# Attention with pooled row sums: one sum unit a head in place of two, a seventh accumulating transfer, and the unit two pairs later

## The chip, the cores and the metric

The kernel runs on one core of a Trainium2 chip. The metric is the device time of one execution in microseconds (us), as the median of several runs. The engines of the core run side by side and meet only at semaphores: PE (TensorE, matrix products), ACT (ScalarE, here the exponentials), DVE (VectorE, here the row maxima), POOL (GpSimd, here the additions), and the queues that issue DMA transfers, above all SP's (SyncE) and POOL's own.

## What is computed

One transformer block on x of shape (2, 2048, 512). Only the attention matters here:

```python
h = _layernorm(x, axis=-1) * (1 + ca) + sa
mixed = h @ Wqkv.T                       # q, k, v: 16 heads of 32 for each of 2 batches
attn = jnp.einsum('gqd,gkd->gqk', q, k) * norm
attn = jax.nn.softmax(attn, axis=-1)     # g = 32 (head, batch) pairs, 2048 x 2048 each
ctx = jnp.einsum('gqk,gkd->gqd', attn, v)
x = x + ga * (ctx @ Wproj.T + bproj)     # then a second norm and the feed-forward part
```

The softmax needs, for each query, the sum over the 2048 keys of its exponentials. The change is about how that sum is formed. The feed-forward part (a gated product, a Hadamard transform folded into the third weight, a down projection) follows and is not touched.

## The kernel before

The program has three blocks: projections to q, k, v; `attend` (from line 697), which is the attention; and `project_and_feed`. The code calls each of the 32 (head, batch) pairs a "head", numbered g = 0 to 31, so that `LAST` is 31.

**A head.** Its 2048 keys are 16 tiles `kt` of 128 keys. For each tile PE forms the scores of four chunks of 512 queries (L958, into `pexp`), ACT takes the exponentials (L1090, into `prob`), and PE multiplies them by the values (`weigh`, L967, into `pctx`). The tiles of `prob`, 128x2048 numbers or 1 MB each, live in a ring of 9. Beside that PE forms, a head ahead, the scores for the row maxima (L910, into the four banks of `pmax`), and DVE reduces them (L1143).

**Order on PE.** A head is 8 "pairs". A pair alternates 8 maxima products (M) with 8 score products, then comes a burst: `weigh` for two tiles of the pair before. The pairs are numbered 0 to 7 here, and the product n of a head (0 to 63) is in pair n // 8. After product 48 the maxima are transposed (`turn`, L915).

**Row sums.** The sum over the keys is formed in two steps. First the 16 tiles of `prob` are added up elementwise into row sums `gsum`: POOL adds some (L1223), and accumulating transfers from POOL's queue add the others (`carry`, L1236, DMA with add), each 1 MB from SBUF to SBUF. There are three buffers `group_sum(k, g)`. k=0 takes tiles 0 to 3 by POOL and 4, 10, 15 by transfer; k=1 takes 5, 6 by POOL and 8, 12, 14 by transfer; k=2 takes 7, 9, 11, 13 and is then added into k=1 by POOL (`merge`, L1253). POOL issues all of it in the order of `head(g)`. Second, PE sums over the 128 partitions: `unit(g, k)` (L983) multiplies `group_sum(k, g)` by a matrix of ones, four matrix products for each of k=0 and k=1, which accumulate in one bank of `pmax`. These products are in full fp32, and the trace shows two records for each, so one unit is 8 records and a head's two are 16.

**Where the unit stands.** `UNIT_AFTER = 31` puts both units of head g-1 at the start of the burst of pair 3 of head g. ACT then copies the bank (`read_sum`, L1105). From there a chain over SP's queue leads to the division of the context: `store_sum` (L846), `fetch_sum` (L851), `invert` on DVE (L1164), `spread_rec` (L856, L861), `divide` on DVE (L1170), `store_ctx` (L840).

**The last head** has no maxima ahead of it, and goes tile by tile. The units of head 30 stand in it after tile 7 (`LAST_UNITS_AT`). Its own row sums go directly to PE (L991). SP loads the context for the first tile of the next block (`first_cin`, L900) only when `store_ctx` of head 30 has landed.

**Buffers.** Each ring buffer of `prob` is written again 9 tiles later, and ACT then waits for whoever read it last: PE, POOL's add, or the transfer (`merged[i]`). `gsum` has two buffers for k=0, two for k=1 and one for k=2.

Of the kernel before, what the change touches and what calls it, by code (L numbers as in the profile page):

```python
# [11 lines left out]
ALU = mybir.AluOpType  # L12
# [12 lines left out]
TOK = TK * P  # L25
# [619 lines left out]
BUFS = (2, 2, 1)  # L645
# [5 lines left out]
CARRIED = (4, 8, 10, 12, 15, 14)  # L651
CARRY_TO = (0, 1, 0, 1, 0, 1)
MERGE_BEFORE = 5
UNITS = 2
ADDS = sum(len(g) - 1 for g in POOLED) + 1
TURN_AFTER, UNIT_AFTER = 48, 31
INVERT_AT = 36
LAST_POOLED = ((0, 1, 2), (4, 5, 6), (7, 9, 10))
LAST_CARRIED = 3
LAST_DIRECT = (8, 11, 12, 13, 14, 15)  # L660
LAST_UNITS_AT = 7
LAST_UNITS = len(LAST_DIRECT) + len(LAST_POOLED)
DIVIDE_AT = 8
LOAD_AT = 16
# [9 lines left out]
def adds_until(kt, pooled=POOLED):  # L674

    n = 0
    for g in pooled:
        for i, k in enumerate(g):
            n += i > 0
            if k == kt:  # L680
                return n + (i == 0)
    raise ValueError(kt)
# [14 lines left out]
def attend(nc, keep, scratch):  # L697
# [6 lines left out]
    OUTS = 16 * QJ  # L704
    OUT = 3
    LAST = HEADS - 1
    LAST_CARRY = [max([i for i, k in enumerate(CARRY_TO) if k == n], default=None) for n in range(UNITS)]
    LAST_BANK = (RING_ORDER.index("unit") + 1) % MR
    LAST_SPARE = [i for i in range(MR) if i not in (LAST_BANK, RING_ORDER.index("unit") % MR)]
    LAST_ER = ER + len(LAST_SPARE)  # L710
    with ExitStack() as ctx:
# [3 lines left out]
        def sem(name):  # L715
            return ctx.enter_context(nc.semaphore(name))
# [38 lines left out]
        last_added = sem("b_last_added")  # L755
        merged = [sem(f"b_merged{i}") for i in range(len(CARRIED))]
        add_done = sem("b_add_done")
        ctx_read = sem("b_ctx_read")
        sum_read = sem("b_sum_read")
        sum_out = sem("b_sum_out")  # L760
# [18 lines left out]
        def exists(g):  # L779

            return 0 <= g < HEADS
# [28 lines left out]
        def group_sum(k, g):  # L810

            return gsum[:, sum(BUFS[:k]) + g % BUFS[k], :]

        with nc.Block() as block:
# [91 lines left out]
            def _(pe):  # L906
# [64 lines left out]
                def unit(g, k):  # L971

                    if k == 0:
                        if exists(g + 2):
                            ring_free(g + 1, "unit")
                        else:
                            pe.wait_ge(m_split, 2 * HEADS)
                    if LAST_CARRY[k] is None:
                        pe.wait_ge(add_done, ADDS * g + adds_until(POOLED[k][-1]))
                    else:  # L980
                        pe.wait_ge(merged[LAST_CARRY[k]], 16 * (g + 1))
                    for j in range(QJ):
                        last = pe.matmul(pmax[j * HD:(j + 1) * HD, ring_bank("unit"), :], ones[:, :],  # L983
                                         group_sum(k, g)[:, j * TOK:(j + 1) * TOK], start=(k == 0),
                                         stop=(k == UNITS - 1))
                    last.then_inc(unit_done, 1)

# [217 lines left out]
            def _(pool):  # L1205
# [3 lines left out]
                def add(g, k, m):  # L1209

                    pooled = LAST_POOLED if is_last(g) else POOLED
                    kt = pooled[k][m]
                    exp_ready(g, kt)
                    if m == 1:
                        if k == UNITS:
                            pool.wait_ge(add_done, ADDS * g)
                        elif g >= BUFS[k]:
                            pool.wait_ge(unit_done, UNITS * (g - BUFS[k]) + k + 1)
                        a = prob_tile(g, pooled[k][0])
                    else:  # L1220
                        pool.wait_ge(add_done, ADDS * g + adds_until(kt, pooled) - 1)
                        a = group_sum(k, g)
                    pool.tensor_tensor(group_sum(k, g), a, prob_tile(g, kt), ALU.add).then_inc(add_done, 1)  # L1223

                def carry(g, i):
# [9 lines left out]
                        pool.wait_ge(add_done, ADDS * g + adds_until(POOLED[k][-1]))  # L1235
                    pool.dma_start(group_sum(k, g), prob_tile(g, kt), accum_op=ALU.add).then_inc(merged[i], 16)  # L1236

                def last_head():

                    add(LAST, 0, 1)  # L1240
                    add(LAST, 0, 2)
                    exp_ready(LAST, LAST_CARRIED)
                    pool.wait_ge(add_done, ADDS * LAST + 2)
                    pool.dma_start(group_sum(0, LAST), prob_tile(LAST, LAST_CARRIED), accum_op=ALU.add).then_inc(merged[0], 16)
                    for k in (1, 2):
                        add(LAST, k, 1)
                        add(LAST, k, 2)

                def merge(g):

                    pool.wait_ge(merged[MERGE_BEFORE - 2], 16 * (g + 1))
                    pool.wait_ge(add_done, ADDS * (g + 1) - 1)
                    pool.tensor_tensor(group_sum(1, g), group_sum(1, g), group_sum(UNITS, g), ALU.add).then_inc(add_done, 1)  # L1253

                def head(g):

                    for m in (1, 2, 3):
                        add(g, 0, m)
                    carry(g, 0)
                    add(g, 1, 1)  # L1260
                    carry(g, 1)
                    add(g, 2, 1)
                    carry(g, 2)
                    add(g, 2, 2)
                    carry(g, 3)
                    add(g, 2, 3)
                    carry(g, 4)
                    merge(g)
                    carry(g, 5)
# [629 lines left out]
```

## Time and profile before

| | us |
|---|---|
| median of 3 runs (range) | 3165.25 (3163.29 to 3165.86) |
| the profiled execution, its own time | 3162.82 |
| its span, first to last instruction | 3160.9 |
| one head in the steady part (pair 0 to pair 0) | 48.4 |
| PE busy | 3098.4 (98%) |
| DVE busy | 1874.6 |
| ACT busy | 1515.4 |
| POOL busy | 1417.3 |

How to read it: the attention takes about 1,500 us of the span, from some 430 us to 1961 us. POOL works in that part alone, so its 45% of the span are close to nine tenths of the attention. A matrix product overlaps with the next one, so PE reads as busy wherever products follow each other closely. The share of the DMA engines is a mean over 16, and a figure above 1 in a very short stretch comes from how packets are booked to it.

### The profile page before, as it was taken

The page shows a single profiled execution, that of the slowest core. Times are in us where ns is not written, and L with a number is a line of the kernel's source. Part 1 is how long each engine was busy: PE and PEld are TensorE (multiplying, and loading weights), DVE is VectorE, ACT ScalarE, POOL GpSimd, SP SyncE. Part 2 cuts the span into 40 slices and gives each one's busy share as a digit, 9 for nine tenths or more (in the row PEclk, how much of TensorE's full clock was granted, in tenths as well). Part 3 has the DMA queues.
Part 4 walks back from the last instruction along what each step waited for, and adds up shares of the span by engine and source line. Part 5 has one row for each costly group of instructions (what it writes and reads, how often), then busy time and mean ns, then how long its engine had stood idle before and what let it go on. Part 6 is the DMA issues. An engine that isn't in the chain of part 4 may idle for free. (4 is left out here: it accounts for less than half of the span.)

```text
span 3160.9 us, 41483 instructions
## 1 busy us (share of the span) xinstructions
PE 3098.4 (98%) x15564; PEld 2109.7 (67%) x15564; DVE 1874.6 (59%) x3184; ACT 1515.4 (48%) x2852; POOL 1417.3 (45%) x487
## 2 busy tenths in 40 slices
PE   6999799999999999999999999999999999999998
PEld 5877555555555555555555554778888888888887
DVE  4444498888888888888888883653323323223232
ACT  3333156766666666667667666453222222222221
POOL 2222058888888888888888886000000000000000
PEclk8999789999999999999999999999999999999999
DMA  6665638888888888888888876662212112121111
GB/s 235 193 193 167 170 74 174 181 177 182 182 180 179 180 184 181 175 186 182 176 182 183 182 156 165 240 229 90 83 34 74 44 61 74 31 73 58 48 58 34
DMA packets 148776, 446.40 MB, mean 141 GB/s; under 512 B 26849, under 2 KB 44513, under 8 KB 113378
## 3 DMA queue, kind: packets, MB, share of 16 engines
q0 software_dynamic: 28592, 204.48, 32.0%
q1 hardware_dynamic: 118930, 239.25, 25.5%
q8 instruction: 127, 2.08, 0.3%
q14 instruction: 71, 0.58, 0.1%
q10 hardware_dynamic: 1056, 0.00, 0.0%
HBM read 166.85 MB, written 80.21 MB: 78 GB/s over the span
## 5 line engine op out<-in xcount | busy, mean ns | idle before, releaser
L1143 DVE TENSOR_REDUCE mxp<-pmax 128x1 f32<-128x512 f32 x2048 | 1251.1, 680 | 254.9 <-PE pmax L910 254.9
L1090 ACT ACTIVATE prob<-pexp 128x512 f32<-128x512 f32 x2023 | 1020.5, 627 | 433.2 <-PE pexp L958 430.7
L910 PE MATMUL pmax<-kst,qst 96*128 96x512 f32 x2048 | 857.1, 426 | 18.5 <-DMA v<-v_scratch 16.0
L958 PE MATMUL pexp<-qst,kst 98*128 98x512 f32 x2023 | 804.6, 400 | 0.6 <-ACT prob L1090 0.6
L51 PE MATMUL pproj<-h2f,w 128*128 128x512 f32 x3072 | 717.4, 389 | 0.0
L51 PEld LDWEIGHTS pproj<-h2f,w 128*128 128x128 f32 x3072 | 576.5, 188 | 119.6
L910 PEld LDWEIGHTS pmax<-kst,qst 96*128 96x128 f32 x2048 | 397.1, 194 | 320.2 <-DVE mxp L1143 166.0
L1223 POOL TENSOR_TENSOR gsum<-gsum,prob 128x2048 f32<-128x2048 f32 x127 | 583.3, 4593 | 36.1 <-ACT prob L1090 23.7
L1223 POOL TENSOR_TENSOR gsum<-prob 128x2048 f32<-128x2048 f32 x96 | 458.6, 4777 | 87.3 <-ACT prob L1090 87.3
L967 PE MATMUL pctx<-prob,v 128*32 128x512 f32 x4096 | 493.4, 598 | 0.0
L958 PEld LDWEIGHTS pexp<-qst,kst 98*128 98x128 f32 x2023 | 381.4, 189 | 124.5 <-ACT prob L1090 12.4
L1760 DVE TENSOR_TENSOR hid<-sil,pproj 128x512 f32<-128x512 f32 x128 | 88.1, 688 | 630.6 <-PE pproj L51 629.0
L51 PE MATMUL pturn<-w,gs 128*128 128x512 f32 x1536 | 370.3, 390 | 0.0
L51 PEld LDWEIGHTS pturn<-w,gs 128*128 128x128 f32 x1536 | 287.3, 188 | 59.2
L1642 ACT ACTIVATE sil<-pproj 128x512 f32<-128x512 f32 x128 | 76.7, 599 | 438.7 <-PE pproj L51 438.7
L967 PEld LDWEIGHTS pctx<-prob,v 128*32 128x32 f32 x4096 | 109.2, 109 | 238.9 <-ACT prob L1090 130.1
L1648 ACT ACTIVATE gs<-hid 128x512 fp32r<-128x512 f32 x128 | 80.9, 632 | 322.5 <-DVE hid L1760 322.5
L1236 POOL DMA_DIRECT2D gsum<-prob x186 | 160.6, 863 | 137.3 <-ACT prob L1090 127.3
L51 PE MATMUL ps_qkv<-ht,wqk 128*128 128x512 f32 x768 | 185.3, 401 | 8.7 <-DVE ht L574 8.7
L51 PEld LDWEIGHTS ps_qkv<-ht,wqk 128*128 128x128 f32 x768 | 144.9, 190 | 45.0 <-issue 10.9
L1253 POOL TENSOR_TENSOR gsum<-gsum 128x2048 f32<-128x2048 f32 x31 | 150.7, 4861 | 1.2 <-DMA gsum<-prob 1.1
L1764 DVE TENSOR_TENSOR gs<-hid,gs 128x512 fp32r<-128x512 f32 x128 | 88.6, 692 | 79.9 <-ACT gs L1648 79.9
(125 smaller groups left out, 1554.2 us busy)
## 6 DMA issues: line engine op xcount, KB each, us to landing
gsum<-prob POOLq DMA_DIRECT2D x187, 1024.0 KB, 7.5
w<-w_scratch SPq DMA_DIRECT2D x128, 256.0 KB, 2.6
qst<-q_scratch SPq DMA_DIRECT2D x96, 256.0 KB, 4.5
kst<-k_scratch SPq DMA_DIRECT2D x96, 256.0 KB, 6.2
q_scratch<-obq SPq DMA_DIRECT2D x32, 512.0 KB, 5.0
k_scratch<-obq SPq DMA_DIRECT2D x32, 512.0 KB, 3.7
xin<-in_L_attn_query_dram SPq DMA_DIRECT2D x8, 1024.0 KB, 8.9
v_scratch<-vst SPq DMA_DIRECT2D x8, 1024.0 KB, 5.7
```

Source lines behind the costliest of these rows:

```text
L51: last = pe.matmul(out, stationary(a, c), moving(b, c), start=start and i == 0, stop=stop and i == n - 1)
L910: pe.matmul(pmax[:, bank, :], qst[0:KR, slot, qt * P:(qt + 1) * P], kst[0:KR, slot, kc * TOK:(kc + 1) * TOK], start=True, stop=True).then_ ...
L958: pe.matmul(score_bank(g, n), kst[:, slot_of(g), kt * P:(kt + 1) * P], qst[:, slot_of(g), j * TOK:(j + 1) * TOK], start=True, stop=True).t ...
L967: last = pe.matmul(pctx[j * HD:(j + 1) * HD, :], v[:, slot_of(g), kt, :], prob_tile(g, kt)[:, j * TOK:(j + 1) * TOK], start=(kt == 0), sto ...
L1090: act.activation(prob_tile(g, kt)[:, j * TOK:(j + 1) * TOK], score_bank(g, n), ACT.Exp, scale=SCALE).then_inc(exp_done, 1)
L1143: dve.tensor_reduce(mxp[:, par, u // QJ, u % QJ:u % QJ + 1], pmax[:, bank, :], X, ALU.max).then_inc(mx_done, 1)
L1223: pool.tensor_tensor(group_sum(k, g), a, prob_tile(g, kt), ALU.add).then_inc(add_done, 1)
L1236: pool.dma_start(group_sum(k, g), prob_tile(g, kt), accum_op=ALU.add).then_inc(merged[i], 16)
L1253: pool.tensor_tensor(group_sum(1, g), group_sum(1, g), group_sum(UNITS, g), ALU.add).then_inc(add_done, 1)
L1648: act.activation(gs[:, h % 2, HI, :], hid[:, :], ACT.Copy).then_inc(g_hi, 1)
L1760: dve.tensor_tensor(hid[:, :], sil[:, :], pl[:, h % 2, :], ALU.mult).then_inc(prod, 1)
L1764: dve.tensor_tensor(gs[:, h % 2, LO, :], hid[:, :], gs[:, h % 2, HI, :], ALU.subtract).then_inc(g_lo, 1)
```

## The change

`UNITS` becomes 1 and a name `FINAL = 1` stands for the buffer that PE sums. A new function `join(g)` on POOL waits until the last transfer into k=0 (`merged[4]`) and the last into k=1 (`merged[5]`) have landed, and issues a seventh transfer for the head, which adds `group_sum(0, g)` into `group_sum(1, g)`. It signals `joined`. `head(g)` calls `join(g - 1)` behind its first addition. PE waits for `joined` and multiplies one buffer instead of two. `UNIT_AFTER` goes from 31 to 47, `LAST_UNITS_AT` from 7 to 9. The buffer k=0 is freed by `joined`.

```diff
-UNITS = 2
+UNITS = 1
+FINAL = 1
-TURN_AFTER, UNIT_AFTER = 48, 31
+TURN_AFTER, UNIT_AFTER = 48, 47
-LAST_UNITS_AT = 7
+LAST_UNITS_AT = 9
...
-                    if LAST_CARRY[k] is None:
-                        pe.wait_ge(add_done, ADDS * g + adds_until(POOLED[k][-1]))
-                    else:
-                        pe.wait_ge(merged[LAST_CARRY[k]], 16 * (g + 1))
+                    pe.wait_ge(joined, 16 * (g + 1))
                     for j in range(QJ):
                         last = pe.matmul(pmax[j * HD:(j + 1) * HD, ring_bank("unit"), :], ones[:, :],
-                                         group_sum(k, g)[:, j * TOK:(j + 1) * TOK], start=(k == 0),
+                                         group_sum(FINAL, g)[:, j * TOK:(j + 1) * TOK], start=(k == 0),
                                          stop=(k == UNITS - 1))
...
-                        if k == UNITS:
+                        if k == 2:
                             pool.wait_ge(add_done, ADDS * g)
+                        elif g >= BUFS[k] and k == FINAL:
+                            pool.wait_ge(unit_done, UNITS * (g - BUFS[k] + 1))
                         elif g >= BUFS[k]:
-                            pool.wait_ge(unit_done, UNITS * (g - BUFS[k]) + k + 1)
+                            pool.wait_ge(joined, 16 * (g - BUFS[k] + 1))
...
+                def join(g):
+
+                    pool.wait_ge(merged[4], 16 * (g + 1))
+                    pool.wait_ge(merged[5], 16 * (g + 1))
+                    pool.dma_start(group_sum(FINAL, g), group_sum(0, g), accum_op=ALU.add).then_inc(joined, 16)
+
                 def last_head():
 
                     add(LAST, 0, 1)
+                    join(LAST - 1)
                     add(LAST, 0, 2)
...
                 def head(g):
 
-                    for m in (1, 2, 3):
-                        add(g, 0, m)
+                    add(g, 0, 1)
+                    if exists(g - 1):
+                        join(g - 1)
+                    add(g, 0, 2)
+                    add(g, 0, 3)
                     carry(g, 0)
```

On PE, a steady head, the burst of pair 3 before the change (L958 scores, L910 maxima, L967 `weigh`, L983 the two units):

```order
396 L958 MATMUL pexp<-qst,kst 128x512
397 L910 MATMUL pmax<-kst,qst 128x512
398 L958 MATMUL pexp<-qst,kst 128x512
399 L983 MATMUL pmax<-gsum,ones 32x512 x8
400 L967 MATMUL pctx<-prob,v 32x512 x8
```

and the burst of pair 5 of the same head after it (L959, L911, L968 and L981 are the same four lines, L916 is `turn`):

```order
430 L959 MATMUL pexp<-qst,kst 128x512
431 L911 MATMUL pmax<-kst,qst 128x512
432 L959 MATMUL pexp<-qst,kst 128x512
433 L981 MATMUL pmax<-gsum,ones 32x512 x4
434 L968 MATMUL pctx<-prob,v 32x512 x8
435 L911 MATMUL pmax<-kst,qst 128x512
436 L916 MATMUL pmax<-ident,mx 16x128
```

The burst of pair 3 has lost its 8 products of sums, and that of pair 5, just ahead of `turn`, has gained 4.

On POOL, from the end of one head into the next, after the change (L1260 is `merge`, L1236 `carry`, L1242 `join`, L1223 the additions):

```order
64 L1260 TENSOR_TENSOR gsum<-gsum 128x2048 [waits b_add_done,b_merged3]
65 L1236 DMA gsum<-prob 128x2048 [waits b_add_done,b_exp_done]
66 L1223 TENSOR_TENSOR gsum<-prob 128x2048 [waits b_joined,b_exp_done]
67 L1242 DMA gsum<-gsum 128x2048 [waits b_merged5,b_merged4]
68 L1223 TENSOR_TENSOR gsum<-gsum,prob 128x2048 [waits b_add_done,b_exp_done] x2
69 L1236 DMA gsum<-prob 128x2048 [waits b_add_done,b_exp_done]
```

The transfer of L1242, with its wait for the two that ran before it, now stands between the first and the second addition of every head.

On PE in the last head, where the units of head 30 are (L991 and L989 are the last head's own sums), before:

```order
4328 L967 MATMUL pctx<-prob,v 32x512 x4
4329 L983 MATMUL pmax<-gsum,ones 32x512 x8
4330 L958 MATMUL pexp<-qst,kst 128x512
```

and after:

```order
4335 L968 MATMUL pctx<-prob,v 32x512 x4
4336 L989 MATMUL pmax<-prob,ones 32x512 x4
4337 L981 MATMUL pmax<-gsum,ones 32x512 x4
4338 L959 MATMUL pexp<-qst,kst 128x512 x3
```

The unit of head 30 has moved two tiles down, behind the `weigh` and the sum of tile 8.

## Rows read from the trace of the kernel before

**Rows 1.** The page: busy us, share and instructions of each engine

```profile
PE 3098.4 (98%) x15564; PEld 2109.7 (67%) x15564; DVE 1874.6 (59%) x3184; ACT 1515.4 (48%) x2852; POOL 1417.3 (45%) x487
```

**Rows 2.** Windows: length, busy PE, PEld, DVE, ACT, POOL, clock, DMA share, GB/s

```profile
1003.40:1009.22 5.82, 5.82 (x36) 3.37 (x33) 5.09 (x9) 4.62 (x9) 5.68 (x3) 1.00 0.92 183
...
1015.01:1022.54 7.53, 7.53 (x52) 3.89 (x48) 4.88 (x8) 4.63 (x9) 6.98 (x3) 1.00 0.76 177
...
1034.12:1040.21 6.09, 6.09 (x37) 3.23 (x33) 5.34 (x10) 4.03 (x8) 5.58 (x3) 1.00 1.00 199
...
997.60:1046.00 48.40, 48.40 (x277) 27.28 (x273) 40.39 (x69) 33.41 (x66) 41.86 (x15) 1.00 0.86 181
```

**Rows 3.** Lines: the units over the whole span

```profile
L983 PE MATMUL pmax<-gsum,ones 128*32 128x512 f32 x496 | 59.6, 598 | 0.0
```

**Rows 4.** Timeline of POOL through that head: start, us, instruction, idle before it

```profile
997.59 4.90 POOL L1253 TENSOR_TENSOR gsum<-gsum 128x2048 f32<-128x2048 f32 x1
1003.03 0.86 POOL L1236 DMA_DIRECT2D gsum<-prob  x1 [0.55 <-POOL gsum L1253]
1003.64 4.91 POOL L1223 TENSOR_TENSOR gsum<-prob 128x2048 f32<-128x2048 f32 x1
1008.70 9.31 POOL L1223 TENSOR_TENSOR gsum<-gsum,prob 128x2048 f32<-128x2048 f32 x2
1018.56 0.86 POOL L1236 DMA_DIRECT2D gsum<-prob  x1 [0.55 <-ACT prob L1090]
1019.16 4.85 POOL L1223 TENSOR_TENSOR gsum<-prob 128x2048 f32<-128x2048 f32 x1
1025.76 0.86 POOL L1236 DMA_DIRECT2D gsum<-prob  x1 [1.74 <-ACT prob L1090]
1032.04 0.87 POOL L1236 DMA_DIRECT2D gsum<-prob  x1
1037.86 0.83 POOL L1236 DMA_DIRECT2D gsum<-prob  x1
```

**Rows 5.** Line L1236: landing of all 186 transfers, min/median/max

```profile
DMA to landing us min/median/max: 6.9/7.5/9.3
```

**Rows 6.** Windows: one accumulating transfer alone; the loads of a head

```profile
1020.10:1024.80 4.70, 4.70 (x34) 2.38 (x27) 2.06 (x4) 2.00 (x4) 3.92 (x1) 1.00 0.99 200
1008.40:1018.20 9.80, 9.80 (x58) 5.94 (x47) 7.95 (x14) 6.35 (x13) 9.32 (x3) 1.00 0.96 228
```

**Rows 7.** The page: POOL's DMA queue, share of 16 engines' span

```profile
q0 software_dynamic: 28592, 204.48, 32.0%
```

**Rows 8.** Timeline of PE and ACT, last head: units, reading of the sum

```profile
1934.20 1.90 PE L983 MATMUL pmax<-gsum,ones 128*32 128x512 f32 x16
1941.13 0.96 PE L958 MATMUL pexp<-qst,kst 98*128 98x512 f32 x3
1936.23 0.60 ACT L1105 ACTIVATE sumo<-pmax 128x512 f32<-128x512 f32 x1 [1.35 <-PE pmax L983]
```

**Rows 9.** Timeline of SP, DVE, ACT and PE behind it, to the next block

```profile
1936.85 0.54 SPq L846 DMA_DIRECT2D sum_scratch<-sumo  x1
1942.43 0.25 DVE L1164 RECIPROCAL recc<-sumc 128x16 f32<-128x16 f32 x1 [13.69 <-DMA sumc<-sum_scratch]
1951.90 1.89 DVE L1170 TENSOR_TENSOR ctxo<-ctxo,recb 128x512 f32<-128x512 f32 x1 [9.22 <-DMA recb<-rec_scratch]
1956.85 0.38 SPq L900 DMA_DIRECT2D cin<-ctx_scratch  x1
1961.83 2.19 ACT L1134 ACTIVATE cs<-cin 128x512 fp32r<-128x512 f32 x4 [4.84 <-DMA cin<-ctx_scratch]
1965.54 4.58 PE L51 MATMUL pproj<-wp,cs 128*128 128x512 f32 x12 [3.88 <-PEq L814]
```

**Rows 10.** Timeline of POOL in the last head: last transfer of head 30, last addition

```profile
1922.71 0.86 POOL L1236 DMA_DIRECT2D gsum<-prob  x1 [0.55 <-ACT prob L1090]
1948.65 4.60 POOL L1223 TENSOR_TENSOR gsum<-gsum,prob 128x2048 f32<-128x2048 f32 x1
```

More of the change, by code:

```diff
@@ L706, in attend @@
     LAST = HEADS - 1
-    LAST_CARRY = [max([i for i, k in enumerate(CARRY_TO) if k == n], default=None) for n in range(UNITS)]
     LAST_BANK = (RING_ORDER.index("unit") + 1) % MR
@@ L757, in attend @@
         add_done = sem("b_add_done")
+        joined = sem("b_joined")
         ctx_read = sem("b_ctx_read")
@@ L1252, in merge @@
                     pool.wait_ge(add_done, ADDS * (g + 1) - 1)
-                    pool.tensor_tensor(group_sum(1, g), group_sum(1, g), group_sum(UNITS, g), ALU.add).then_inc(add_done, 1)
+                    pool.tensor_tensor(group_sum(FINAL, g), group_sum(FINAL, g), group_sum(2, g), ALU.add).then_inc(add_done, 1)
                 def head(g):
-                    for m in (1, 2, 3):
-                        add(g, 0, m)
+                    add(g, 0, 1)
[3 more added lines that the diff above has]
+                    add(g, 0, 3)
                     carry(g, 0)
```

## Prediction

> **What bounds the kernel now.** The page comes first: PE is busy for 98% of the span, no other engine for more than 59% [rows 1]. Since the products overlap, such a figure doesn't prove that PE sets the pace, so the pairs of one steady head come next, in the windows [rows 2]. The head there runs from 997.60 to 1046.00, 48.40 us. An ordinary pair (pair 1, from 1003.40) takes 5.82 us. Pair 3, from 1015.01, has the two units in its burst and takes 7.53 us; its PE records are 16 more (x52 against x36). Pair 6, with the transposition of the maxima, takes 6.09 us. In all of them DVE is busy for 4.9 to 5.3 us and ACT for 4.0 to 4.6, both less than the pair. So a pair is as long as its list on PE, and the units stand on the path that sets the end.
>
> Third, what feeds the units. POOL is busy 41.86 us of the head [rows 2] and so idle for 6.54; its order through the head is in its timeline [rows 4]. An accumulating transfer takes 6.9 to 9.3 us from issue to landing, 7.5 in the median [rows 5]. The DMA engines are busy 0.86 of the head [rows 2]. Last, the chain behind the units of head 30, which leads into the next block [rows 8, 9].
>
> **The change part by part.**
>
> *Half the unit's products go.* Pair 3 is 7.53 - 5.82 = 1.71 us longer than pair 1 for two units, and pair 1 even has DVE's division in it (5.09 us of DVE against 4.88). I take 1.72, that is 0.86 us a unit. The whole program has 496 records of them [rows 3], 16 for each of 31 heads. Thirty of these heads have their unit inside a steady head (heads 1 to 30 carry the units of 0 to 29), so 30 x 0.86 = 25.8 us leave PE's path. The head gets 48.40 - 0.86 = 47.54 us long. What is late next: nothing that the windows show, since DVE then has 40.39 and ACT 33.41 us of work in 47.54 [rows 2].
>
> By the Trainium skill ("Perfetto Trace Analysis", Identifying the Most-Contended Engine) matmul busy time is a poor sign of how near TensorE is to its limit, and the busy share of weight loads a better one; weight loads are busy 27.28 of 48.40 us here [rows 2], 56%. Read strictly, PE would have room and the units would cost nothing. The difference between pair 1 and pair 3 speaks against that reading, and it is priced below as rival 4.
>
> *The unit moves from pair 3 to pair 5.* The remaining 0.86 us is in another burst, at the same price. Its bank must be free (the maxima product four ring places earlier must be reduced), which stands the same way as before, one burst before pair 6 in place of pair 4. The burst gives DVE its time to catch up, and pair 6, in which DVE has its two extra operations and is busiest (5.34 us), gets the longer one ahead of it. Nothing or a gain of up to 0.2 us a head; I take nothing. ACT's reading of the sum moves along, and SP's `store_sum` with it. That one is queued ahead of SP's `max_row`, which must land before the next head starts. The burst of `weigh` has 16 records, like two units, so some 1.8 us: it starts near 1034.12 - 1.8 = 1032.3 before, and near 1030.5 with two units gone ahead of it. One unit of 0.86 at its start, then ACT's reading of 0.6 (as in [rows 8]), ends by 1032.5. The maxima are split only after pair 6 has begun, at 1034.12 - 0.86 = 1033.3, so `max_row` waits for nothing new. Zero.
>
> *POOL gets a wait and an issue.* The last transfer of head g-1 is issued at 1003.03 [rows 4], lands some 7.5 us later [rows 5], at 1010.5. POOL ends its first addition of head g at 1008.55 (1003.64 + 4.91). `join` so makes it wait for 2.0 us and then issue for 0.86. Queued behind it on POOL are the second and third addition, the transfer of tile 4, and all the rest of the head. They come 2.9 us later at first. POOL's idle time was 6.54; take off 0.86 for the shorter head, 2.0 and 0.86, and 2.8 remain. It lies at the later transfers, where POOL waited for ACT (1.74 us ahead of the one at 1025.76), so POOL has caught up near 1032. Cost zero, and the cover is 2.8 us a head. If it is exceeded, it's still some while until PE feels it: the tightest user is ACT, which writes tile 7 in the buffer whose last reader is the transfer issued at 1003.03. That is the second half of pair 3, about 1015.01 + 5.8 / 2 = 1017.9, against a landing at 1010.5: 7.4 us.
>
> *A seventh transfer.* It starts near 1010.6, beside the loads of q, k and v, in a stretch where the DMA engines are busy at 0.96 [rows 6]. A single accumulating transfer alone is 4.70 x 0.99 = 4.7 us of all 16 engines [rows 6]. From the queue's total, 0.320 x 3160.9 = 1011 us [rows 7] over 195 MB-sized transfers (187 sums, 8 of the weights, by 204.48 MB) gives 5.2. The head had 0.86 x 48.40 = 41.6 us of DMA work, and gets 46.3 to 46.8 in 47.54. That is 97% to 98%: full, but it goes in. Together with the loads the join may need twice its 7.5 us, landing by 1025; PE wants it at 1030.5. Later transfers follow at 5.5 to 7 us from each other, as now. Cost zero at the lower bound. At the upper one, with 9.3 us landings, the join's landing moves but 5 us of cover remain.
>
> *The last head.* This is where the move costs. Before, the two units of head 30 start at 1934.20 and ACT reads at 1936.23 [rows 8], 2.03 later. Now the unit stands behind tile 8's products, which end at 1941.13 [rows 8]. As the two units are no longer ahead of these, that is 1941.13 - 1.72 = 1939.4. One unit less makes the reading 2.03 - 0.86 = 1.17 later: 1940.6. That is 1940.6 - 1936.2 = 4.4 us later. Behind it hangs the whole chain [rows 9]: sum stored from 1936.85, inverted at 1942.43, division at 1951.90, context loaded from 1956.85, ACT at 1961.83, first product of the next block at 1965.54. Every link waits for the one before it (DVE idle 9.22 us for `recb`, ACT 4.84 for `cin`, PE for the block), so the 4.4 us come through whole. Bounds: 3.5, if the slow link behind the load of x gets faster, and 7, if the join lands late. For that: the last transfer of head 30 is issued at 1922.71 [rows 10], lands at 1930.2, the join lands at 1937.8, and PE is there at 1939.4, so 1.6 us of cover; with two landings of 9.3 PE would wait 2 us. POOL's last addition of the program, ending at 1953.25 [rows 10], moves by 2.7 to 1956 and stays ahead of PE's use.
>
> **Sum.** 25.8 - 4.4 = 21.4 us. The span goes from 3160.9 to 3139.5, the profiled execution from 3162.82 to 3141.4. The median of the runs is 2.4 above the profiled one, so the forecast for the median is 3165.25 - 21.4 = 3143.9 us, 0.68% faster.
>
> **The rivals.**
>
> 1. *The change as forecast, but the seventh transfer and the wait take part of it back.* POOL's cover of 2.8 us is used up if the landings lengthen to about 10 us, because join's wait grows by as much; each us beyond costs 30 us. The DMA share of 97% speaks for it, the spacing of the present transfers against. With half the head's gain lost: 12.9 us, 3157; I let it reach from 3148 to 3160.
>
> 2. *The DMA engines become the bound, slower than before.* The loads of a head are 9.8 x 0.96 = 9.4 us of work [rows 6]. If an accumulating transfer really occupies the engines for as long as the closest two issues are apart, 1037.86 - 1032.04 = 5.8 us [rows 4], a head has 7 x 5.8 + 9.4 = 50.0 us of DMA work, POOL falls behind without end, and the ring of `prob` passes that on to ACT and PE: (50.0 - 48.4) x 30 + 4.4 = +52, 3218 us. It decides from (47.54 - 9.4) / 7 = 5.45 us a transfer; slower than today from 5.6. For it: full stretches at 0.96 to 1.00. Against: the 4.7 us of the lone transfer and the 5.2 of the queue.
>
> By the Trainium skill ("Collectives: The Full Stack", The bandwidth ceiling) an add in the DMA path needs two source reads, which doubles the read traffic for each byte delivered. The 200 GB/s of the lone transfer against 228 in the stretch with loads [rows 6] agree with a dearer transfer, though not with one of double cost.
>
> 3. *A smaller loss at the tail.* If the chain in the last head has slack that I don't see, the 4.4 us vanish: 3139.5.
>
> 4. *No change.* PE's list gets shorter but the pace is set by something else (the room that the weight loads show). Then only the tail is left, up to +4: 3165 to 3169. Against it: pair 3 against pair 1.
>
> **How the numbers follow.** Forecast (3139 to 3148, with the bounds of the tail and 0.8 to 0.9 a unit) 0.70, of which rival 3 has 0.04. Rival 1 0.14, rival 2 0.09, rival 4 0.07. The range of 8 in 10 takes the forecast's own and most of rival 1: 3139 to 3158. About 0.2%, 6 us, is what a measurement of this kernel can tell from no change. Faster by more (below 3158.9): 0.70 + 0.13 = 0.83. Within: the rest of rival 1 and rival 4, 0.08. Slower: 0.09.
>
> **What the profile after would show.** The units' records at 248 in place of 496. Pair 3 near 5.8 us, pair 5 near 6.65, a head 47.5. POOL waits some 2 us for a transfer ahead of `join` in each head, and no wait of PE or ACT on a transfer appears. DMA share of the head 0.97. In the last head ACT reads the sum 4.4 us later relative to the head's start, and the first product of the next block starts near 1944 (1965.5 - 21.4). I am wrong if ACT waits for a transfer in steady heads, if heads stay at 48.4, or if POOL never waits for ACT any more.

## The result, and the profile after

| | before | after |
|---|---|---|
| median of 4 runs (range), us | 3164.98 (3163.29 to 3165.86) | 3198.76 (3194.51 to 3199.72) |
| the profiled execution, its own time | 3162.82 | 3197.84 |
| its span | 3160.9 | 3196.1 |
| 30 intervals between heads, mean | 48.29 | 49.14 |

An interval runs from ACT's reading of the context in one head to that in the next. The ratio is 1.0105, 95% interval 1.0087 to 1.0122: the change makes the kernel 1% **slower**, where 0.68% faster was forecast. It misses the forecast by 54.9 us, and the range by 40.8.

The page after, its first rows (busy us, share, instructions of each engine; then the DMA share in tenths in 40 slices, and POOL's DMA queue: packets, MB, share of 16 engines):

```profile
PE 3104.3 (97%) x15316; PEld 2099.4 (66%) x15316; DVE 1918.6 (60%) x3184; ACT 1523.6 (48%) x2852; POOL 1446.2 (45%) x518
...
DMA  6665549999999999999999987672212112121111
...
q0 software_dynamic: 33056, 236.99, 36.7%
```

Against [rows 1], PE has 248 records fewer, which is the half of 496 that was forecast [rows 3], and still is busy for 5.9 us more. DVE is busy for 44.0 us more, with the same number of instructions. POOL has 31 instructions more.

Two groups of the page's costliest instructions (busy us, mean ns of one | idle time before it, and what ended it):

```profile
L911 PE MATMUL pmax<-kst,qst 96*128 96x512 f32 x2048 | 868.6, 431 | 41.0 <-DVE mxp L1141 24.9
...
L1260 POOL TENSOR_TENSOR gsum<-gsum 128x2048 f32<-128x2048 f32 x31 | 142.2, 4589 | 48.6 <-DMA gsum<-prob 48.6
```

The first of them in the kernel before:

```profile
L910 PE MATMUL pmax<-kst,qst 96*128 96x512 f32 x2048 | 857.1, 426 | 18.5 <-DMA v<-v_scratch 16.0 <-DVE mxp L1143 2.5
```

Two more, for the steady part from 560 to 1900 us, where 27 divisions (L1168) and 27 joins (L1242) have records, and then the divisions (L1170) of the kernel before in the same stretch:

```profile
L1168 DVE TENSOR_TENSOR ctxo<-ctxo,recb 128x512 f32<-128x512 f32 x27 | 67.0, 2483 | 0.0
L1242 POOL DMA_DIRECT2D gsum<-gsum x27 | 23.2, 861 | 77.0 <-DMA gsum<-prob 77.0
```

```profile
L1170 DVE TENSOR_TENSOR ctxo<-ctxo,recb 128x512 f32<-128x512 f32 x28 | 19.1, 683 | 0.0
```

PE now waits for DVE: of its idle time ahead of the maxima products 24.9 us end with DVE's reductions, 2.5 before. A division takes 2.48 us in the mean; before, 28 of them took 0.68 each. POOL waits for transfers at two places: 2.9 us a head ahead of the join, 1.6 ahead of the merge, where it hardly waited before.

**One head of POOL.** Its timeline (start, us, instruction, idle before it) from one merge to the next:

```profile
1007.14 4.58 POOL L1260 TENSOR_TENSOR gsum<-gsum 128x2048 f32<-128x2048 f32 x1 [1.56 <-DMA gsum<-prob]
1012.27 0.86 POOL L1236 DMA_DIRECT2D gsum<-prob  x1 [0.55 <-ACT prob L1088]
1012.88 4.88 POOL L1223 TENSOR_TENSOR gsum<-prob 128x2048 f32<-128x2048 f32 x1
1020.74 0.86 POOL L1242 DMA_DIRECT2D gsum<-gsum  x1 [2.99 <-DMA gsum<-prob]
1021.35 9.60 POOL L1223 TENSOR_TENSOR gsum<-gsum,prob 128x2048 f32<-128x2048 f32 x2
1031.49 0.86 POOL L1236 DMA_DIRECT2D gsum<-prob  x1 [0.55 <-ACT prob L1088]
...
1047.80 1.43 POOL L1236 DMA_DIRECT2D gsum<-prob  x1
...
1055.64 4.58 POOL L1260 TENSOR_TENSOR gsum<-gsum 128x2048 f32<-128x2048 f32 x1 [0.97 <-DMA gsum<-prob]
```

From merge to merge it is 48.50 us, and in none of it does POOL wait for ACT in earnest. The 0.55 that is put down to ACT stands wherever a transfer had to wait for the addition just ahead of it, and [rows 4] has it with the merge named in its place. The waits for ACT of [rows 4] (1.74 us at one transfer) are gone. So POOL runs as fast as it can, and that is slower than PE's list of 47.54 us.

**Where PE loses it.** DVE and PE in that head:

```profile
1009.38 2.90 DVE L1168 TENSOR_TENSOR ctxo<-ctxo,recb 128x512 f32<-128x512 f32 x1
...
1012.93 0.50 PE L911 MATMUL pmax<-kst,qst 96*128 96x512 f32 x1 [0.96 <-DVE mxp L1141]
```

The division of the kernel before, in the same place of its head:

```profile
1002.93 0.68 DVE L1170 TENSOR_TENSOR ctxo<-ctxo,recb 128x512 f32<-128x512 f32 x1
```

The division starts while POOL's late merge is running (to 1011.72) and ends 0.56 us behind it, so it takes 2.90 us, not 0.68. In the kernel before, the merge ended at 1002.49 and the division ran from 1002.93 to 1003.61, in the gap ahead of POOL's next addition at 1003.64. It is so all along: of the 28 divisions in steady heads of the changed kernel, 24 end 0.55 to 0.56 us behind the end of a merge, whatever they then take (1.35 to 4.72 us), and the other four, which start about when the merge ends or later, take 0.68. Now the reductions come late, and PE waits 0.96 us for a bank of maxima. In another head it is more: the merge ends at 616.13, the division takes 3.24 us, and PE waits longer.

```profile
617.35 0.50 PE L911 MATMUL pmax<-kst,qst 96*128 96x512 f32 x1 [1.30 <-DVE mxp L1141]
...
620.32 2.85 PE L968 MATMUL pctx<-prob,v 128*32 128x512 f32 x16
```

```profile
618.00:620.00 2.00, 2.00 (x7) 1.07 (x6) 2.00 (x4) 1.53 (x3) 2.00 (x1) 0.71 0.98 197
620.00:622.00 2.00, 2.00 (x9) 0.40 (x12) 1.48 (x3) 0.77 (x2) 2.00 (x1) 0.50 1.24 254
622.00:624.00 2.00, 2.00 (x16) 0.96 (x9) 0.36 (x1) 0.05 (x1) 0.13 (x1) 0.94 0.87 209
```

Behind the 1.30 us of waiting the granted clock (the third number from the end of each window) falls to 0.50, that is 1.2 GHz in place of 2.4, for some 3.4 us over the three windows, and a burst of `weigh` takes 2.85 us in place of 1.92. That head is 51.05 us long. Before, the clock is 1.00 in all of the steady attention. Over the whole run the head intervals read 47.57, 47.51, 47.67, 51.05, 47.73, 51.63, 48.85, 49.19, and so on: the first three are as forecast, then the loss begins. The first division stands only in the third of them, and takes 1.35 us. POOL falls behind from the start: its first four merges begin 47.97, 48.64 and 49.50 us apart, while PE's heads take 47.5 to 47.7.

**The account.** The thirty intervals sum to 1474.1 us, before to 1448.6: 25.4 more. The part from the last of these readings to the first product of the next block is 54.96 us, before it was 45.89: 9.1 more. With 0.4 ahead of the first head that is 34.9, and the span has grown by 35.2.

**What a late division costs, and what the clock adds.** The clock fell in ten of the 29 steady heads, and these are 50.8 to 53.7 us long; in the other 19 it stayed at 1.00, and they are 47.4 to 49.7 long, the longer the longer their division: 47.5 us with one of 0.68, 48.9 with one of 2.61, 49.2 with one of 3.02, 49.7 with one of 3.50. Three heads in which the clock fell had divisions of 3.23 to 3.25 us and took 50.8 to 51.1. So a fall costs some 1.5 us, an estimate from these heads, and the falls together (one was twice as long) about a third of the 50.7 us that the 29 heads take beyond 47.54 each; the rest is the blocked division.

### The profile page after: what moved, and what is told of

It is laid out like the page before. It is cut to its first block and busy times, and to the rows that moved or that the text cites. A ratio compares the mean times of both kernels' runs of the same rounds, so it can differ in the third digit from the quotient of the medians.

```text
span 3196.1 us, 41049 instructions
## 1 busy us (share of the span) xinstructions
PE 3104.3 (97%) x15316; PEld 2099.4 (66%) x15316; DVE 1918.6 (60%) x3184; ACT 1523.6 (48%) x2852; POOL 1446.2 (45%) x518
## 3 DMA queue, kind: packets, MB, share of 16 engines
q1 hardware_dynamic: 118930, 239.25, 25.4%
## 5 line engine op out<-in xcount | busy, mean ns | idle before, releaser
L911 PE MATMUL pmax<-kst,qst 96*128 96x512 f32 x2048 | 868.6, 431 | 41.0 <-DVE mxp L1141 24.9
L959 PE MATMUL pexp<-qst,kst 98*128 98x512 f32 x2023 | 809.1, 402 | 0.6 <-ACT prob L1088 0.6
L911 PEld LDWEIGHTS pmax<-kst,qst 96*128 96x128 f32 x2048 | 397.9, 194 | 367.9 <-DVE mxp L1141 230.7
L1223 POOL TENSOR_TENSOR gsum<-gsum,prob 128x2048 f32<-128x2048 f32 x127 | 629.9, 4960 | 5.6 <-ACT prob L1088 0.7
L968 PE MATMUL pctx<-prob,v 128*32 128x512 f32 x4096 | 504.6, 610 | 0.0
L1223 POOL TENSOR_TENSOR gsum<-prob 128x2048 f32<-128x2048 f32 x96 | 466.7, 4862 | 61.3 <-ACT prob L1088 61.3
L959 PEld LDWEIGHTS pexp<-qst,kst 98*128 98x128 f32 x2023 | 383.9, 190 | 122.3 <-ACT prob L1088 12.5
L968 PEld LDWEIGHTS pctx<-prob,v 128*32 128x32 f32 x4096 | 110.8, 111 | 249.8 <-ACT prob L1088 133.4
L1236 POOL DMA_DIRECT2D gsum<-prob x186 | 199.0, 1070 | 62.6 <-ACT prob L1088 42.3
L1260 POOL TENSOR_TENSOR gsum<-gsum 128x2048 f32<-128x2048 f32 x31 | 142.2, 4589 | 48.6 <-DMA gsum<-prob 48.6
```

What stands on the lines that cost most here:

```text
L911: pe.matmul(pmax[:, bank, :], qst[0:KR, slot, qt * P:(qt + 1) * P], kst[0:KR, slot, kc * TOK:(kc + 1) * TOK], start=True, stop=True).then_ ...
L959: pe.matmul(score_bank(g, n), kst[:, slot_of(g), kt * P:(kt + 1) * P], qst[:, slot_of(g), j * TOK:(j + 1) * TOK], start=True, stop=True).t ...
L968: last = pe.matmul(pctx[j * HD:(j + 1) * HD, :], v[:, slot_of(g), kt, :], prob_tile(g, kt)[:, j * TOK:(j + 1) * TOK], start=(kt == 0), sto ...
L1260: pool.tensor_tensor(group_sum(FINAL, g), group_sum(FINAL, g), group_sum(2, g), ALU.add).then_inc(add_done, 1)
```

## The experiments

Two theories stood at the start, A and B. **A**: the division. DVE's division is blocked while POOL's addition runs, and this alone holds PE. **B**: the DMA engines. Seven transfers and the loads fill them. **C** was formed after the first four runs: POOL's own round (its work, the fixed gaps behind additions, and its waits for transfers) is longer than PE's head. All runs were timed against the kernel before (3163.8 to 3164.2 us beside them).

**The units' price, without the seventh transfer.** PE multiplies the second buffer alone, nothing is joined, so the first buffer's part of the sum is left out (the join in the last head goes too, and the copy of the sum adds 1; both are not shown in the cut):

```diff
-                    pe.wait_ge(joined, 16 * (g + 1))
+                    pe.wait_ge(merged[4], 16 * (g + 1))
+                    pe.wait_ge(merged[5], 16 * (g + 1))
...
-                            pool.wait_ge(joined, 16 * (g - BUFS[k] + 1))
+                            pool.wait_ge(merged[4], 16 * (g - BUFS[k] + 1))
...
-                    if exists(g - 1):
-                        join(g - 1)
```

> The changed kernel without the seventh transfer: PE waits for the last transfers into both buffers and sums buffer 1 alone; POOL neither waits nor issues behind its first addition. Left out: the part of the row sum in buffer 0 (1 is added to each sum in its place). The division is as in the changed kernel. Both theories: 3140 to 3146 us, heads of 47.5 us, the division back at 0.68 us. If it stays above 3160, the shorter and later unit itself costs, and neither theory holds.

Measured: 3139.85 us, ratio 0.9926 (0.9910 to 0.9943). All heads take 47.5 us, the division 0.73. So half of the units' products are worth what was forecast, and the whole loss sits in what the join brings.

**The join's wait without its DMA work.** The seventh transfer moves 128 of 2048 columns:

```diff
-                    pool.dma_start(group_sum(FINAL, g), group_sum(0, g), accum_op=ALU.add)...
+                    pool.dma_start(group_sum(FINAL, g)[:, 0:128], group_sum(0, g)[:, 0:128], accum_op=ALU.add)...
```

> The changed kernel with the seventh transfer cut to 128 of 2048 columns; POOL's wait and issue stay. Left out: the part of the row sum in buffer 0 for the other columns (1 is added to each sum). This keeps POOL's wait of 2 to 3 us and takes the DMA work away. If the fullness of the DMA engines makes the merge late: POOL waits about 2 us at the join, then catches up, the merge waits under 0.5 us for its transfer, the division takes 0.7 us, 3141 to 3150 us. If POOL's own wait is enough to make the merge late: the division stays above 2 us and the time above 3180.

Measured: 3198.2 us, ratio 1.0109 (1.0092 to 1.0126), the time of the changed kernel. Its lines from 560 to 1900 us:

```profile
L1260 POOL TENSOR_TENSOR gsum<-gsum 128x2048 f32<-128x2048 f32 x28 | 128.2, 4578 | 45.3 <-DMA gsum<-prob 45.3
L1168 DVE TENSOR_TENSOR ctxo<-ctxo,recb 128x512 f32<-128x512 f32 x27 | 65.3, 2420 | 0.0
L1242 POOL DMA_DIRECT2D gsum<-gsum x27 | 23.2, 861 | 78.2 <-DMA gsum<-prob 78.2
```

The waits and the long divisions are the same with 15/16 of the seventh transfer gone. In this kernel theory B is out: the work of the transfer costs nothing, POOL's wait and issue cost it all, 58 us against the run above.

**Theory A: no division.** A write of one column stands in its place:

```diff
-                    dve.tensor_tensor(ctxo[:, g % OUT, :], ctxo[:, g % OUT, :], recb[:, :], ALU.mult)...
+                    dve.memset(ctxo[:, g % OUT, 0:1], 1.0)...
```

> The changed kernel, but DVE's division of the context (two inputs from SBUF) is replaced by writing one column with a constant; the semaphores stay. Left out: the normalisation of 31 of the 32 heads. Theory A (the division waits behind POOL's merge, DVE then holds up PE, and PE's clock falls): every steady head is 47.5 us long, no stretch of the attention at the lower clock, 3142 to 3150 us. Theory B (the DMA engines or POOL are the bound, the ring of exponentials passes it on): the heads stay at about 49 us on the mean, 3185 us or more.

Measured: 3283.02 us, ratio 1.0374 (1.0357 to 1.0392). Theory A fell, and most instructively: with the division gone the kernel is 84 us slower still. Its first four heads take 47.5 to 47.6 us, the fifth takes 55.3, and the others to the last steady one 48.3 to 57.3. Its POOL and ACT, and windows, in one later head:

```profile
1037.53 0.86 POOL L1236 DMA_DIRECT2D gsum<-prob  x1 [0.55 <-POOL gsum L1260]
1038.14 4.87 POOL L1223 TENSOR_TENSOR gsum<-prob 128x2048 f32<-128x2048 f32 x1
1050.52 0.86 POOL L1242 DMA_DIRECT2D gsum<-gsum  x1 [7.52 <-DMA gsum<-prob]
```

```profile
1050.06 2.08 ACT L1088 ACTIVATE prob<-pexp 128x512 f32<-128x512 f32 x4 [4.10 <-DMA gsum<-prob]
```

```profile
1046.00:1050.00 4.00, 0.81 (x4) 0.38 (x2) 2.46 (x5) 0.00 (x0) 0.00 (x0) 1.00 0.97 221
1050.00:1054.00 4.00, 3.29 (x14) 0.89 (x17) 0.00 (x0) 2.08 (x4) 3.48 (x2) 0.50 0.79 183
```

Nothing holds PE to POOL's pace here until POOL is so late that its last transfer runs beside the loads of q, k and v. Then it lands 12.5 us after its issue (7.9 in the head shown of the changed kernel), the join waits 7.5, ACT waits 4.10 for a buffer of `prob`, PE stands still and its clock halves. So the blocked division was not the cause of the loss. It was the place where POOL's lag reached PE first, and it held PE back before a dearer place was reached.

**The division elsewhere.** Everything is computed.

```diff
-DIVIDE_AT = 8
+DIVIDE_AT = 18
```

> The changed kernel with DIVIDE_AT = 18 in place of 8: the whole computation, only DVE's division comes ten reductions later, where POOL sits in its wait for the join. Theory A: the division meets no addition in most heads and takes about 0.7 us, heads of 47.5 to 48 us, 3145 to 3160 us. Theory B: no change from 3198.

Measured: 3243.98 us, ratio 1.0268 (1.0244 to 1.0291), with joins that wait 130.8 us over 26 and divisions of 2.27 us. Worse than the changed kernel by 45 us: the division is as long at its new place, and the join waits longer (5.0 us against 2.9 in the steady part).

**Theory C: the join one addition later.** Everything is computed; only the join's wait has another addition ahead of it.

```diff
                     add(g, 0, 1)
+                    add(g, 0, 2)
                     if exists(g - 1):
                         join(g - 1)
-                    add(g, 0, 2)
                     add(g, 0, 3)
```

> The whole computation; join stands behind POOL's second addition instead of its first, one addition (4.7 us) later. Theory C, formed after the first four runs: POOL's own round is the bound. With the join behind the first addition it is 48.5 to 49.1 us, of which 3.0 are the wait for the last transfer; without that wait it is some 45.5 us, less than PE's 47.54. So: no wait at the join, heads of 47.5 us, division 0.7 us, 3139 to 3146 us. Theory B (the DMA work of the seventh transfer): it stays above 3180 us, as the transfer is the same.

Measured: **3143.61 us, ratio 0.9936 (0.9920 to 0.9953)**, faster than both kernels, and within 0.3 us of the forecast for the change. So close a fit is in part luck: in its profile the heads gave 0.6 us more than forecast and the tail cost 0.7 less, while 1.0 us came in ahead of the first head. Its POOL, and its windows (a pair without a unit, the pair with it, the pair with the transposition, a head):

```profile
999.85 4.59 POOL L1223 TENSOR_TENSOR gsum<-gsum,prob 128x2048 f32<-128x2048 f32 x1
1004.39 0.84 POOL L1242 DMA_DIRECT2D gsum<-gsum  x1
...
1029.65 4.58 POOL L1223 TENSOR_TENSOR gsum<-gsum,prob 128x2048 f32<-128x2048 f32 x1 [0.90 <-ACT prob L1088]
1035.84 0.87 POOL L1236 DMA_DIRECT2D gsum<-prob  x1 [1.61 <-ACT prob L1088]
```

```profile
1012.04:1017.97 5.93, 5.93 (x33) 3.35 (x33) 4.98 (x9) 4.13 (x8) 5.38 (x3) 1.00 1.06 220
1017.97:1024.65 6.68, 6.68 (x42) 3.64 (x41) 5.10 (x9) 4.62 (x9) 6.57 (x3) 1.00 1.05 227
1024.65:1030.74 6.09, 6.09 (x34) 3.23 (x34) 5.34 (x10) 4.03 (x8) 4.77 (x3) 1.00 1.05 222
1006.25:1053.80 47.55, 47.55 (x265) 26.90 (x265) 40.39 (x69) 33.50 (x66) 42.73 (x16) 1.00 0.95 205
```

The join finds its transfers landed and doesn't wait, POOL waits for ACT again, and a head takes 47.55 us with seven full transfers and the DMA engines at 0.95. The seventh lands 11.3 us after its issue and nobody minds.

**Two additions later.** The join stands directly ahead of the transfer of tile 4.

```diff
                     add(g, 0, 1)
-                    if exists(g - 1):
-                        join(g - 1)
                     add(g, 0, 2)
                     add(g, 0, 3)
+                    if exists(g - 1):
+                        join(g - 1)
                     carry(g, 0)
```

> The whole computation; join behind the third addition, just ahead of the transfer of tile 4. The seventh transfer then starts when the loads of the head have ended, but the six others come close behind. Theory C: 3139 to 3146 us, as with the join behind the second. Theory B: above 3180 us. If it is slower than the run with the join behind the second addition, the sum for PE has come too late, and PE waits for joined.

Measured: 3198.64 us, ratio 1.0109 (1.0092 to 1.0126). Theory C's forecast missed, and theory B's held. The two transfers stand 0.6 us apart:

```profile
1008.83 4.57 POOL L1260 TENSOR_TENSOR gsum<-gsum 128x2048 f32<-128x2048 f32 x1 [2.59 <-DMA gsum<-prob]
...
1028.88 0.82 POOL L1242 DMA_DIRECT2D gsum<-gsum  x1
1029.47 1.10 POOL L1236 DMA_DIRECT2D gsum<-prob  x1
```

```profile
DMA to landing us min/median/max: 6.9/10.1/13.8
```

The others now land in 10.1 us in the median (7.9 in the changed kernel), the merge waits 74.6 us over 28 for them, and the divisions take 2.12 us in the mean. One more run tells whether that is the transfer's work or the place in POOL's order:

```diff
-                    pool.dma_start(group_sum(FINAL, g), group_sum(0, g), accum_op=ALU.add)...
+                    pool.dma_start(group_sum(FINAL, g)[:, 0:128], group_sum(0, g)[:, 0:128], accum_op=ALU.add)...
...
                     add(g, 0, 3)
                     if exists(g - 1):
                         join(g - 1)
```

> The join behind the third addition, as in the run that came out at 3198.6 us, with its transfer cut from 2048 to 128 columns (the second row sum's remaining columns miss the first row sum; the copy of the sum adds a constant to keep it positive). POOL's order and its waits on semaphores are the same, only the DMA work beside tile 4's transfer is gone. If it was the join's work close ahead of tile 4's transfer that made the later ones land late (10.1 us in the median), they now land in 7 to 8.5, the heads take 47.5 us and the time is 3139 to 3145 us. If it is the place in POOL's order (the issue between the additions and the carry), the time stays at 3190 to 3200 us.

Measured: 3144.02 us, ratio 0.9939 (0.9922 to 0.9955), landings back at 7.6, the merge's wait at 0.4 us in all. So here it is the transfer's work, close ahead of another. Theory B holds at this place and not at the changed kernel's: what counts is the spacing of the transfers, not their sum.

**Theory C, tried from the other side: less work for POOL.** The join in the changed kernel's own place, all seven transfers whole, but the addition behind the join only half as wide:

```diff
-                    pool.tensor_tensor(group_sum(k, g), a, prob_tile(g, kt), ALU.add).then_inc(add_done, 1)
+                    n = QJ * TOK // 2 if k == 0 and m == 2 and not is_last(g) else QJ * TOK
+                    pool.tensor_tensor(group_sum(k, g)[:, 0:n], a[:, 0:n], prob_tile(g, kt)[:, 0:n], ALU.add).then_inc(add_done, 1)
```

> The changed kernel with the join in its own place and all seven transfers whole; the second addition of each head into k=0 (the one behind the join) covers 1024 of the 2048 columns, so that half of tile 2 is missing from the sum. POOL gets some 2.3 us shorter a head, PE, ACT, DVE and the DMA work are left alone. Theory C (POOL's own round of 48.5 to 49.1 us, its waits for transfers included, is longer than PE's 47.54): the round becomes 46.2 to 46.8 us, shorter than PE's, so every head takes 47.5 us, the division stays near 0.7 us, and the time is 3140 to 3146 us. Rival, the DMA work (seven transfers and the loads fill the engines): nothing of it is taken away, so the time stays at 3190 to 3200 us, with the division at 2 us and more.

Measured: 3143.28 us, ratio 0.9939 (0.9923 to 0.9956). POOL in it:

```profile
1035.08 0.86 POOL L1237 DMA_DIRECT2D gsum<-prob  x1 [1.61 <-ACT prob L1088]
...
1048.63 0.86 POOL L1243 DMA_DIRECT2D gsum<-gsum  x1 [1.99 <-DMA gsum<-prob]
1049.24 7.40 POOL L1224 TENSOR_TENSOR gsum<-gsum,prob 128x1024 f32<-128x1024 f32 x2
```

```profile
L1243 POOL DMA_DIRECT2D gsum<-gsum x28 | 24.1, 861 | 71.7 <-DMA gsum<-prob 71.7
```

The join still waits, 2.0 us in this head and 2.6 in the mean. A round that was 1.0 to 1.6 us too long for PE's head and is now some 2.2 us shorter (two additions in 7.40 us, not 9.60) takes the whole loss away. This is the closest test of theory C, since neither the DMA work nor PE, ACT or DVE was touched.

**The wait in the kernel before.** The two waits of the join, without its transfer, behind the first addition:

```diff
                     add(g, 0, 1)
+                    if exists(g - 1):
+                        pool.wait_ge(merged[4], 16 * g)
+                        pool.wait_ge(merged[5], 16 * g)
                     add(g, 0, 2)
                     add(g, 0, 3)
```

> The kernel before, with both units and no seventh transfer; POOL only waits, behind its first addition, until the last two transfers of the head before have landed. Theory C: POOL's round becomes 48.49 less the issue of 0.6, 47.9 us, still below this kernel's head of 48.40, so 3162 to 3172 us. If a wait at that place costs by itself, whatever the length of the head: above 3180 us.

Measured: 3166.23 us over 10 runs, ratio 1.0009 (0.9999 to 1.0018), no difference at the level of 0.2%. POOL waits 56.7 us over 28, 2.0 a head:

```profile
L1223 POOL TENSOR_TENSOR gsum<-gsum,prob 128x2048 f32<-128x2048 f32 x110 | 514.1, 4673 | 80.4 <-DMA gsum<-prob 56.7 <-ACT prob L1090 19.5
```

In a head of 48.4 us, and without the issue of 0.86, the wait fits. It doesn't in one of 47.54 with the issue.

**The blocked division by itself.** The kernel before, with the division put into one of POOL's additions in every head.

```diff
-DIVIDE_AT = 8
+DIVIDE_AT = 12
```

> The kernel before with DIVIDE_AT = 12 in place of 8, the whole computation. DVE's division then falls into POOL's first addition instead of the gap behind the merge. If a division (two inputs from SBUF) waits until POOL's addition has ended: it takes 2.5 to 3 us in every steady head, PE then waits 1 to 2 us for DVE in it, its clock falls for some microseconds, heads of 49.5 to 51.5 us, 3195 to 3260 us. If the two don't disturb each other: 0.7 us and 3163 to 3167 us.

Measured: 3207.7 us, ratio 1.0137 (1.0120 to 1.0153):

```profile
1118.24 4.90 POOL L1223 TENSOR_TENSOR gsum<-prob 128x2048 f32<-128x2048 f32 x1
```

```profile
1120.95 2.75 DVE L1170 TENSOR_TENSOR ctxo<-ctxo,recb 128x512 f32<-128x512 f32 x1
```

The addition ends at 1123.14, the division at 1123.70. It takes 2.8 us in the mean, and the heads with a division are 49.8 to 50.1 us long (one 51.2), 1.5 more than before. The clock didn't fall in any of them. PE waits only some 0.5 us a head for DVE in them; behind that wait it goes on at DVE's pace, and its busy time is 3127.0 us where the kernel before has 3098.4.

## Why the prediction was wrong

**The step that failed** is "POOL gets a wait and an issue", with its "POOL's idle time was 6.54; take off 0.86 for the shorter head, 2.0 and 0.86, and 2.8 remain". The subtraction takes all idle time for cover. It wasn't.

- Some 0.55 us stand between an addition and a transfer that waits for it. The head shown has three of them without any wait for ACT, 1.65 us, and no faster ACT would take them away.
- The join's wait was put at 2.0 us, from a landing of 7.5. It is 2.6 in the mean where POOL keeps its time (the run with the half addition), and 2.9 in the changed kernel. There the transfers land in 7.9 us in the median, and such a gap stands here too: in the head shown the transfer issued at 1012.27 has landed 7.9 us later, at 1020.2, and the join is issued at 1020.74.
- The merge's wait for its transfer was left out. It is 1.56 and 0.97 us in the head shown and the next, and 1.6 in the mean, now that POOL hardly waits for ACT in between.

So the account of a head is 41.86 + 0.86 of work, 1.65 of gaps, 3.0 and 1.0 of waits, 48.4 us, against the 48.50 that the trace shows and the 47.54 that PE wants. A surplus of 3 us of cover, as the prediction had it, was a deficit of 1. For a deficit the prediction had said "it's still some while until PE feels it", through the ring of exponentials, 7.4 us away. But a lag that adds up 1 us a head gets through any slack in 30 heads, and it didn't even come to the ring: DVE's division is tied to POOL's additions and was met first, in the fourth head.

**The term of the DVE** was missing altogether. The prediction moved POOL by some us and never asked what runs beside it on DVE. The division, in a 1.15 us gap between two of POOL's additions before, was not in the rows as something to protect. The prediction names it once, as what lifts DVE from 4.88 to 5.09 us in pair 1, but only its last 0.21 us are in that window, which begins at 1003.40. By the Trainium skill ("SBUF — State Buffer", Who interferes with whom) a VectorE instruction with two SBUF inputs and a GpSimd instruction that reads SBUF exclude each other, and the second waits for the first to end. The trace agrees: the division waits for the end of POOL's instruction in this kernel (1012.28 against 1011.72) and in the run with DIVIDE_AT = 12 (1123.70 against 1123.14), while the reductions, one input each from `pmax`, go on at 0.68 us beside the additions.

**Right:** half the unit's price. Pair 5 with one unit takes 6.68 us where 6.65 was forecast, and a head 47.55 against 47.54, in the run with the join one addition later. The first three heads of the changed kernel have it too. **Right:** the move of the unit to pair 5 costs nothing (same run). **Right by its sum, incomplete by its place:** the seventh transfer. A DMA share of 0.95 to 0.96 of a head (0.97 to 0.98 was forecast) holds no one up where the transfers are spread, but the join put 0.6 us ahead of another did cost 54.6 us between two otherwise equal runs (3198.64 and 3144.02). **Somewhat too high, then too low:** the tail. From the last but one reading of the context to the first product of the next block it was 90.60 us before. It should have been 89.74 with one unit less, and 94.1 with the 4.4 of the forecast. With the join one addition later it is 93.43, so with POOL on time the tail costs 3.7 us. In the changed kernel it is 99.66, so 9.9 us. POOL enters the last head late, and there ACT waits for a transfer; that this wait makes the whole difference is not shown:

```profile
1961.33 1.09 ACT L1088 ACTIVATE prob<-pmax 128x512 f32<-128x512 f32 x2 [2.79 <-DMA gsum<-prob]
```

**The rivals.** Rival 1 had the right mechanism, cover that is used up and a join's wait that grows. But it gave the loss a limit at "half the head's gain", where a bound of 48.5 to 49.1 us a head takes the gain and more. Rival 2 had the right side and the wrong owner: it had POOL fall behind because the DMA engines have 5.45 us or more of work a transfer, and cutting 15/16 of the seventh transfer changed nothing. Its idea, "POOL falls behind without end", is what happened. Rival 4, no change, fell with the run without the seventh transfer, whose heads take 47.5 us; rival 3, slack at the tail, with the 3.7 us above. "I am wrong if ... POOL never waits for ACT any more" was the right sign to look for.

## What to carry to other kernels

An engine's idle time is cover only as far as it is waiting for the engine that sets the pace: take off the fixed gaps and the waits for its own transfers first, and compare the engine's own round with the new, shorter one of the bound. When a wait is added, put other work ahead of it (here one addition of 4.6 us turned 1.0105 into 0.9936), and don't put its transfer next to another. Before a stream of additions on POOL is shifted, look at which DVE instructions with two SBUF inputs sit in its gaps.

## What the runs showed of the hardware that was not expected

- A division of 0.68 us on DVE that starts within an addition of POOL lasts until some 0.56 us after the addition's end: 2.8 us in the mean in the run with DIVIDE_AT = 12, 1.35 to 4.72 us in the changed kernel.
- An idle stretch of 1.30 us on PE was followed by some 3.4 us at a granted clock of 0.50. The ten steady heads of the changed kernel with such a fall had PE waits of 1.19 to 2.74 us. The waits up to 1.08 us in other heads had none. But it isn't the length of the wait alone, as the one of 1.53 us below had none either. That the waits bring the slower clock is how I read these rows; no run took it apart.

```profile
1111.18 0.50 PE L911 MATMUL pmax<-kst,qst 96*128 96x512 f32 x1 [1.53 <-DVE mxp L1141]
```

- PE's busy time grows when DVE holds it up, without any fall of the clock: by 28.6 us (3098.4 to 3127.0) in the run with DIVIDE_AT = 12. So the 31 us by which PE is busier in the changed kernel (3104.3) than in the run with the join one addition later (3073.0), with the same number of products, are not the clock's alone.
- A transfer of 1 MB with an add, issued 0.6 us ahead of another, lengthens the landings of the others, from 7.6 to 10.1 us in the median.
- Removing work from the engine that seemed to be the blocker made the kernel 84 us slower. The lag that the blocked division kept small had a dearer end.
